# First loads in the head, another order of convolution and gate products, eight images without a loop

### Which function is being tuned?

```python
xz = conv1x1(input_f, in_w, in_b)
x, z = split(xz, 2, axis=1)
f1 = conv1x1(x, c1_w, c1_b)          # 256 channels, 32 x 32
f2 = conv2s2(f1, c2_w, c2_b)         # strided 2x2, 16 x 16
f3 = conv2s2(f2, c3_w, c3_b)         # strided 2x2, 8 x 8
# _ssm for each of f1, f2, f3, forwards and flipped, 16 states each:
xd = einsum('bdl,kd->blk', x, xw);  dts, Bs, Cs = xd[..., :8], xd[..., 8:24], xd[..., 24:]
delta = softplus(einsum('blr,dr->bld', dts, dtw) + dtb)
h = h * exp(delta * A) + delta * B * x      # step by step along the image
y = sum over the states of h * C, + x * D
out = conv1x1(y1 * silu(z), out_w, out_b)   # z is the gate
# then attention (8 heads, 1024 tokens) and the feed-forward layer, for each image
```

### Which lines change?

All eight images are written out one after the other: the loop, its barrier and its clearing of semaphores are gone, and the last image has no head and no group statistics for a next one (`if r < B - 1`). The first three C rows and C2 are loaded in the head (`first_loads`), ahead of the output stores; the first block waits for all four. The products of the first strided convolution stand in units 0 to 2, those of the second in 5 and 6; the gate groups move to units 5 to 8, 9 to 12, 20 to 23 and 24 to 26. The step sizes of item 1 go to banks 0 and 1 and are made in unit 0 rather than 2. One semaphore for four stores becomes four. Indentation that only follows the missing loop is left out below.

```diff
-TURN = 4
+TURN = B
 HEAD_RAISES = {..., "c_out": 16,
+               "c2_in": 16, "c_in_0": 16, "c_in_1": 16, "c_in_2": 16}
-CONV_AFTER = {_u: CONV_STEPS[4 * _u - 12:4 * _u - 8] for _u in range(3, 7)}
-CONV_AFTER |= {_u: CONV_STEPS[4 * _u - 16:4 * _u - 12] for _u in range(8, 12)}
-GATE_BANK = (2, 3, 2, 3)
-GATE_AFTER = ((8, 9, 10, 11), (20, 21, 22, 23), (29, 30, 31, 32), (31, 32, 33, 34))
-GATE_KEPT = (12, 24, 33, 35)
+CONV_AFTER = {0: CONV_STEPS[0:6], 1: CONV_STEPS[6:12], 2: CONV_STEPS[12:16], 5: CONV_STEPS[16:24], 6: CONV_STEPS[24:32]}
+GATE_BANK = (2, 3, 3, 2)
+GATE_AFTER = ((5, 6, 7, 8), (9, 10, 11, 12), (20, 21, 22, 23), (24, 25, 26, 26))
+GATE_KEPT = (9, 13, 24, 27)
...
 def first_steps(pe, s, half, j):
     elif j == 0:
-        pe.wait_ge(*s["step_act"](2))
-    mm = spread_dt(pe, 1, half, DT_BANK + j, 0, BANK, BANK * j)
+        pe.wait_ge(*s["rest_dve"](1))
+        pe.wait_ge(*s["xc_act"](1))
+    mm = spread_dt(pe, 1, half, (DT_BANK, 0)[half] + j, 0, BANK, BANK * j)
...
+def first_loads(sp, s):
+    store_c(sp, s["xc_act"](1), s["c_out"], 0, 0, L1)
+    sp.wait_ge(*s["c_out"](16))
+    sp.wait_ge(*s["sp_dve"](5))
+    for j in range(3):
+        c_row(sp, j, s[f"c_in_{j}"])
+    sp.dma_start(C2, t["c2"]).then_inc(s["c2_in"].sem, 16)
...
 # end of SyncE's part of the first block
-    store_c(sp, first["xc_act"](1), first["c_out"], 0, 0, L1)
-    sp.wait_ge(*first["c_out"](16))
+    first_loads(sp, first)
+    for name in ("c_in_0", "c_in_1", "c_in_2", "c2_in"):
+        sp.wait_ge(*first[name](16))
...
-with nc.Fori(0, B // TURN, hint_back_edge=True) as turn:
...
 # sync_image
-    if r:
-        sp.wait_ge(*head["sp_dve"].before())
-    for j in range(N_LOADS):
+    sp.dma_start(C3, t["c3"]).then_inc(c3_in.sem, 16)
+    for j in range(3, N_LOADS):
         load_c(j)
-        if j == 2:
-            sp.dma_start(C2, t["c2"]).then_inc(c23_in.sem, 16)
-            sp.dma_start(C3, t["c3"]).then_inc(c23_in.sem, 16)
...
     sp.wait_ge(*proj_pe(8))
-    load_ahead(sp, gn_next, t["x"][TURN * turn + r + 1])
+    if r < B - 1:
+        load_ahead(sp, gn_next, t["x"][r + 1])
     sp.dma_start(W2, t["fc2"]).then_inc(w2_in.sem, 16)
-    store_c(sp, head["xc_act"](1), head["c_out"], 0, 0, L1)
+    if r < B - 1:
+        first_loads(sp, head)
     for ct, done in ((0, 1), (2, 2), (1, 3), (3, 4)):
         sp.wait_ge(*fin_pool(done))
-        ... .then_inc(stored.sem, 16)
-    sp.wait_ge(*head["c_out"](16))
+        ... .then_inc(stored[ct].sem, 16)
...
 # tensor_image: waits of the gate groups, of unit 13 and of unit 27
-    pe.wait_ge(*(step_act((4, 6, 6)[n - 1]) if n else conv_act(2)))
+    pe.wait_ge(*(conv_act(2), conv_act(4), step_act(4), rest_dve(2))[n])
 if u == 13:
-    pe.wait_ge(*z_act(1))
+    pe.wait_ge(*z_act(2))
 elif u == N_STATE + 11:
-    pe.wait_ge(*z_act(2))
+    pe.wait_ge(*z_act(4))
...
+if r == B - 1:
+    pe.wait_ge(*w2_in(16))
+    for o in range(DT):
+        second_products(o, range(HT))
+    return
...
 # scalar_image
-    if u == 2:
-        steps(1)
+    if u == 0:
+        steps(1)
+    elif u == 2:
         exponential(1)
...
-    elif u == 7:
+    elif u == 4:
         keep_conv(0, 0)
         keep_conv(0, 1)
-        quad(1, 2)
-    elif u == 12:
+    elif u == 7:
         keep_conv(1, 0)
         keep_conv(1, 1)
+        quad(1, 2)
...
-nc.all_engine_barrier(sems_to_clear=range(min(s.sem.num for s in signals), max(s.sem.num for s in signals) + 1))
...
-    "x": w["x"].reshape(B, C, L1)[[*range(B), 0]],
+    "x": w["x"].reshape(B, C, L1),
```

More of the change, by code:

```diff
@@ L100 @@
 HEAD_RAISES = {"conv_pe": 4, "conv_act": 4, "xp_pe": 2, "dts_act": 2, "hi_act": 1, "xc_act": 1, "low_act": 2, "rest_dve": 1, "low_done": 1,
[L101 removed]
+               "dt_pe": 2, "step_act": 2, "exp_act": 1, "quad_act": 3, "sp_dve": 5, "c_out": 16,
+               "c2_in": 16, "c_in_0": 16, "c_in_1": 16, "c_in_2": 16}
 LEAD = 0.01414102567721349
@@ L342, in build @@
         x_in = signal("x_in", 32)
-        c23_in = signal("c23_in", 32)
+        c3_in = signal("c3_in", 16)
         proj_in = signal("proj_in", 16)
         w2_in = signal("w2_in", 16)
-        stored = signal("stored", 16 * CT)
+        stored = [signal(f"stored_{ct}", 16) for ct in range(CT)]
         gn_next = {name: signal(f"gn_{name}", n) for name, n in GN_RAISES.items()}
@@ L365, in build @@
         c_out = signal("c_out", 16 * 3)
-        c_in = [signal(f"c_in_{i}", 16 * len(range(i, N_LOADS, 3))) for i in range(3)]
+        c_in = [signal(f"c_in_{i}", 16 * len(range(i + 3, N_LOADS, 3))) for i in range(3)]
         b_rows = signal("b_rows", N_STEPS)
@@ L1738, in vector_image @@
                     group_stats(dve, gn_next)
-                    token_scale(1, first, first_cs)
+                token_scale(1, first, first_cs)
+                if r < B - 1:
                     group_deviations(dve, gn_next, GN_BANK)
-                    token_scale(1, second, second_cs)
-                    dve.wait_ge(*tn_dve(SCALED_AT[3]))
-                    for ct in (2, 3):
-                        nc.vector.tensor_tensor(T[:, ct, :], T[:, ct, :], TN[:, ct, :], ALU.add).then_inc(tokens_dve.sem, 1)
+                token_scale(1, second, second_cs)
@@ L1746, in vector_image @@
+                dve.wait_ge(*tn_dve(SCALED_AT[3]))
+                for ct in (2, 3):
+                    nc.vector.tensor_tensor(T[:, ct, :], T[:, ct, :], TN[:, ct, :], ALU.add).then_inc(tokens_dve.sem, 1)
+                if r < B - 1:
                     dve.wait_ge(*tokens_dve(2))
@@ L1750, in vector_image @@
                     vector_head(dve, head)
-                    for o in range(DT):
-                        dve.wait_ge(*fc2_pe(o + 1))
-                        nc.vector.scalar_tensor_tensor(out=DL[:, o, :], in0=LL[:, o, :], scalar=-0.5, in1=ps[:, FC2_BANKS[o], :],
-                                                       op0=ALU.mult, op1=ALU.add).then_inc(dl_dve.sem, 1)
-                        dve.wait_ge(*dl_dve(2 * o + 1))
-                        nc.vector.tensor_scalar(DL[:, o, :], DL[:, o, :], vec("fc2_b", o), 0.5, ALU.add, ALU.mult).then_inc(dl_dve.sem, 1)
@@ L1757, in vector_image @@
-                    if r == TURN - 1:
-                        dve.wait_ge(*head["low_done"](1))
-                        dve.wait_ge(*head["sp_dve"](5))
-                def gpsimd_image(pool, r):
-                    def softplus(i, part):
-                        s, half, cs, fs = ITEMS[i]
-                        k, width = 5 * (i - 1), cs.stop - cs.start
-                        p = SPP[:, 0:width]
-                        if part:
-                            pool.wait_ge(*sp_pool(k + part))
-                        if part < 3:
-                            pool.wait_ge(*exp_act(i))
-                            pool.wait_ge(*quad_act(6 * (i - 1) + 2 * part + 2))
-                            ins = nc.gpsimd.tensor_tensor(p, p if part else SPE[:, 0:width], SPQ[:, part % 2, 0:width], ALU.mult)
-                        elif part == 3:
-                            pool.wait_ge(*step_act(2 * i if i < 4 else 14))
-                            ins = nc.gpsimd.tensor_tensor(DELTA[i], DELTA[i], p, ALU.add)
-                        else:
-                            ins = nc.gpsimd.tensor_tensor(DU[i], DELTA[i], inputs(fs.start, width), ALU.mult)
-                        ins.then_inc(sp_pool.sem, 1)
-                    def low(part, u):
-                        src, cs, spl = X_PARTS[part]
-                        pool.wait_ge(*low_act(2 * part))
-                        pool.wait_ge(*weighed(u + 1))
-                        nc.gpsimd.tensor_tensor(SPL[64:96, spl], SPLR[64:96, cs], SPLT[64:96, cs], ALU.subtract).then_inc(low_done[part].sem, 1)
-                    for u in range(N_UNITS):
-                        g = GROUPS[u // N_STATE]
-                        j, at = c_load(u)
-                        pool.wait_ge(*c_in[j % 3](16 * (j // 3) + 16))
-                        if u in (N_STATE + 2, N_STATE + 11):
-                            pool.wait_ge(*low_done[1 if u == N_STATE + 2 else 2](1))
-                        pool.wait_ge(*scanned(STEP_AT[u + 1]))
-                        if u >= 3:
-                            pool.wait_ge(*summed(2 * (u - 2)))
-                        if g.level == 1:
-                            ins = nc.gpsimd.tensor_tensor(HC[u % 3], H[:, u % 3, :], CB[:, j % 3, :], ALU.mult)
-                        else:
-                            k = DIRS * DT
-                            c = CB[:, j % 3, at:at + g.n].unsqueeze(1).broadcast_to((P, k, g.n))
-                            hc, h = halved(HC[u % 3][:, 0:k * g.n], g.n), halved(H[:, u % 3, 0:k * g.n], g.n)
-                            ins = nc.gpsimd.tensor_tensor(hc, h, c, ALU.mult)
-                        ins.then_inc(weighed.sem, 1)
-                        for i, at in ((1, 4), (2, N_STATE + 5), (3, 2 * N_STATE + 4), (4, 3 * N_STATE + 5)):
-                            part, odd = divmod(u - at, 2)
```

(177 more changed lines are left out.)

1724 lines of the change are left out of this document (865 added, 859 removed).

### What did one profiled run look like?

The page is one execution under the profiler, slowest core; times in us unless marked ns, Lnnn a source line. Parts: engine busy times, 40 slices in busy tenths (PEclk is TensorE's granted clock), DMA queues, the critical chain, the costliest instruction groups (busy, mean ns, idle before and its releaser), DMA issues. The chain is left out here.

```text
span 6071.3 us, 51854 instructions
## 1 busy us (share of the span) xinstructions
PE 5471.7 (90%) x17808; PEld 2532.4 (42%) x17808; DVE 4449.1 (73%) x5825; ACT 2546.8 (42%) x3390; POOL 3231.5 (53%) x1508
## 2 busy tenths in 40 slices
PE   7889998899988999889988899888998889988899
PEld 3343443434434444344433444334443344443444
DVE  4986669766697666967679675896758957599674
ACT  3633345333453334533345343553435524355243
POOL 2854448444583545835458253683527725378252
PEclk8999999999999999999999999999999999999999
DMA  4410024100341003400033000330004300043001
GB/s 164 143 63 1 19 107 143 49 1 28 108 145 35 0 28 119 142 28 1 28 126 138 26 1 28 139 133 18 1 29 153 128 7 1 36 159 115 7 1 42
DMA packets 101734, 400.57 MB, mean 66 GB/s; under 512 B 11480, under 2 KB 12528, under 8 KB 96896
## 3 DMA queue, kind: packets, MB, share of 16 engines
q1 hardware_dynamic: 101472, 397.26, 18.3%
HBM read 379.16 MB, written 18.06 MB: 65 GB/s over the span
## 5 line engine op out<-in xcount | busy, mean ns | idle before, releaser
L1834 POOL TENSOR_TENSOR arena<-arena 128x1024 f32<-128x1024 f32 x448 | 1079.4, 2409 | 1158.4 <-ACT arena L1439 1105.2
L1797 POOL TENSOR_TENSOR arena<-arena 128x1024 f32<-128x1024 f32 x512 | 1206.0, 2359 | 446.9 <-DVE arena L1504 218.7
L1504 DVE TENSOR_TENSOR_SCAN arena<-arena,ps 128x512 f32<-128x512 f32 x1024 | 1270.5, 1241 | 5.6 <-POOL arena L1797 3.3
L853 PE MATMUL ps<-arena,ident 128*128 128x512 f32 x2048 | 995.1, 605 | 33.3 <-POOL arena L1797 33.3
L1255 ACT ACTIVATE arena<-arena,vecs 128x1024 f32<-128x1024 f32 x512 | 586.5, 1147 | 738.8 <-DVE arena L1504 635.4
L1439 ACT ACTIVATE arena<-ps 128x1024 f32<-128x1024 f32 x512 | 519.7, 1025 | 666.5 <-PE ps L1036 648.6
L1663 DVE TENSOR_REDUCE maxima<-ps 128x1 f32<-128x1024 f32 x512 | 607.7, 1221 | 247.1 <-PE ps L1013 242.4
L1034 PE MATMUL ps<-qk_parts 128*128 128x512 f32 x2048 | 621.9, 426 | 24.9 <-DVE arena L1676 14.8
L827 PE MATMUL ps<-scans,sel 96*128 96x512 bf16 x1024 | 359.9, 394 | 294.7 <-DVE arena L1504 275.5
L1484 DVE TENSOR_TENSOR ps<-scans,ps 128x512 f32<-128x512 f32 x768 | 519.4, 677 | 71.1 <-PE ps L827 64.1
L853 PEld LDWEIGHTS ps<-arena,ident 128*128 128x128 f32 x2048 | 391.6, 194 | 360.6 <-issue 260.2
(11 more groups left out here) (183 smaller groups left out, 7750.2 us busy)
## 6 DMA issues: line engine op xcount, KB each, us to landing
arena<-c_rows SPq DMA_DIRECT2D x552, 512.0 KB, 3.6
arena<-in_x SPq DMA_DIRECT2D x34, 1024.0 KB, 7.9
arena<-in_fc SPq DMA_DIRECT2D x8, 2048.0 KB, 12.5
out<-arena SPq DMA_DIRECT2D x32, 512.0 KB, 2.7
arena<-in_proj SPq DMA_DIRECT2D x9, 1024.0 KB, 4.8
scans<-in_c SPq DMA_DIRECT2D x8, 1024.0 KB, 8.5
arena<-in_c SPq DMA_DIRECT2D x8, 1024.0 KB, 10.5
scans<-in_fc SPq DMA_DIRECT2D x1, 4096.0 KB, 18.3
```

The costliest lines, as they stand in the source:

```text
L853: mm = pe.matmul(out, ident[:], HC[u % 3][:, BANK * k:BANK * k + BANK], start=False, stop=n == N_STATE - 1)
L1504: ins = nc.vector.tensor_tensor_scan(h[:, cs][:, w], DECAY[u % 2][:, cs][:, w], ring(t)[:, w], start, ALU.mult, ALU.add)
L1797: ins = nc.gpsimd.tensor_tensor(HC[u % 3], H[:, u % 3, :], CB[:, j % 3, :], ALU.mult)
L1834: nc.gpsimd.tensor_tensor(sums, PR[:, 0, :] if kt == 1 else sums, PR[:, i % 4, :], ALU.add).then_inc(den_pool.sem, 1)
```

### What were the times without the change?

| | before |
|---|---|
| median of 3 runs | 6076.16 us |
| profiled execution's own time | 6077.53 us |
| its span | 6071.3 us |
| mean granted TensorE clock | 0.972 of full |
| TensorE matmuls busy | 5471.7 us (90%), 17808 |
| VectorE busy | 4449.1 us (73%) |
| ScalarE busy | 2546.8 us (42%) |
| GpSimd busy | 3231.5 us (53%) |
| HBM read, written | 379.16 MB, 18.06 MB |

### Did it help?

Faster: a run takes 1.0% less time than it did.

The kernel after the change takes 6011.39 us (median of 4 runs, 6009.98 to 6012.88) against 6076.62 us for the one before (4 runs, 6072.97 to 6078.51): a ratio of 0.9895, with a 95% interval of 0.9879 to 0.9911, or 65.2 us less. The profiled execution took 6012.88 us, its span is 6011.1 us.

The account below looks back on a forecast made before the run. TensorE is busy 90% of the span, but the change was taken to act where VectorE's scans lead, at image edges and in the last tail. Terms -22.5 - 10 - 16 - 14 + 9 = -53.5 give about 6022 us, range 5998 to 6044.

Parts of the forecast that it names:

- Step 1: Last tail: without the head for an image nobody reads it shortens about 21.5 us, plus one for dropped group statistics.
- Step 2: Loop edge between fourth and fifth image: VectorE's 10.07 us wait for TensorE, held by barrier and clearing, goes: 10 us.
- Step 3: Six inner edges: C rows loaded after all stores cost VectorE 3.92 us against 1.24; 2.7 each, 16 us saved.
- Step 4: Strided convolution moved under units 0 to 2, thinner gate groups: 2 to 3 us an image, 20 us, 14 kept.
- Step 5: Start: first block waits for C rows and 1 MB weights, landing at 105 where scans formerly started about 96: +9 us.
- The strongest way to the other side: Step operations in unit 0 and gate waits at 13, 27 hold scans 8 us an image, about 6087 us; slower 0.03.

### Why was the prediction right, and which of its terms were off?

The forecast was 6022 us, within 5998 to 6044; measured were 6011.4 us. The saving was forecast as 53.5 us and is 65.2. The mechanisms named held, but the terms were not all of the right size: about 6 of the missing 11.7 us are the term of the inner edges, and 2.5 to 4.4 lie outside the span, in a term that the prediction didn't have.

**The main cause.** In the scans TensorE spreads a B row for each of VectorE's operations, GpSimd multiplies what VectorE has scanned by a C row that a DMA broadcasts from memory, and TensorE adds GpSimd's products up. The largest part of the gain is the opening of each image, its first 16 scans: over the eight images it went from 267.1 to 239.5 us. Before, the first three C rows of an image were issued only after the four output stores of the image before; GpSimd waited for them nine times, 40.7 us in all. TensorE takes its work in order, so its first sum, held by GpSimd, held the B rows behind it, and VectorE, which leads in the scans, stood still, for 3.92 us at the edge that the prediction read. With only these three rows put back behind the stores the kernel took 6040.7 us, 29.3 more than the kernel after the change, and each of the seven openings behind an edge was 5.3 us longer. The second part is the last head: with the unused head and statistics alone put back the kernel took 6035.8 us, 24.4 more. The loop's edge is the third: with a barrier and a clearing between the fourth and the fifth image, and no loop, it took 6022.9 us, 11.5 more.

**Step 1, the tail without the head that nobody reads, -22.5 us.** Right. The last image's stretch from the last hidden product on is 51.4 us before and 29.1 after, 22.3 us, and its hidden products are 0.9 us shorter without the statistics among them.

**Step 2, the edge at which the loop turned, -10 us.** Right in size: the time from VectorE's last operation of the fourth image to the first scan of the fifth went from 11.8 to 1.1 us. The prediction laid it to the barrier and the clearing. Without a loop but with both the edge is 11.1 us, so it is theirs and not the jump's; but 7.1 of the 11.8 us pass before the barrier, until the last output store has landed, and only 1.5 from there to the end of the clearing. A part was missing: the execution's own time is 4.3 to 6.2 us beyond its span with the loop and 1.8 without it. With the barriers but no loop it is 1.75, so this goes with the loop, by what mechanism the traces don't show.

**Step 3, C rows ahead of the stores at the six inner edges, -16 us.** The mechanism was right and this term was too small. I took 2.7 us an edge, the difference between two single waits of VectorE, one at an inner edge and one at the loop's edge. The whole opening of the six images behind inner edges was 33.5 to 35.5 us, 206.0 in all, and becomes 29.9 each, 26.4 less, of which some 5 belong to the places of the products (0.8 us an image): about 22 us. With the old places kept, putting the rows late costs 24.5 us (6042.4 against 6017.9) over seven edges. A wait of 0.60 us just before the one I read, and the differences between edges, were left out; one edge is a sample of one.

**Step 4, other places for the convolution and gate products, -14 us.** Right in the stages: the scans grow by 16.4 us over eight images when the old places are put back. The extra waits I feared from gate results awaited in the unit that keeps them (a unit is two scans) do not show: units 8 to 15, with the first of these waits, took 30.7 us before and 30.4 after, and the stretch with the second, units 16 to 31, 58.0 to 58.3 us in both. In the total the same edit costs only 6.5 us (6017.9 against 6011.4), or some 10 when each of the two is set against the kernel before as timed beside it (6073.0 and 6076.6): attention and the stretch before it, which it doesn't touch, came out 9.5 us shorter in that kernel. How much of the 65.2 us is due to the places is not settled.

**Step 5, given back at the start, because the first block waits for the C rows and the convolution weights C2, +9 us.** Right in size: the first scan comes at 108.2 us instead of 98.5, and VectorE is idle for 9.62 us while C2 lands. Yet it is hardly a price of waiting in the first block. When the block no longer waits, the scans start 9.1 us sooner, but 6.7 of these are lost again, since TensorE meets the first convolution product in unit 0 and holds the B rows behind it until C2 is there; that kernel took 6013.0 us. The price is that of needing C2 at unit 0 of the first image.

**The strongest way to the other side** was that the step operations pulled into unit 0 on ScalarE and the waits at units 13 and 27 hold the scans, for 8 us an image. All eight openings take 29.9 us, and the stretches with these two units take no longer than before, so they cost nothing that shows.

TensorE's order is what links three of these steps. The Trainium skill, PSUM — Partial Sum Buffer, section Engine vs sequencer instructions, says that matmuls start and complete in program order. The traces agree: when the first image doesn't wait for C2 in its first block, the B row behind six convolution steps comes only when these are done, and VectorE is idle for 5.66 us.

For the jump itself the Trainium skill, Runtime: NRT & Kernel Launch, section Instruction fetch mechanics, says that a taken branch to a target outside the two pages at hand has to wait until the page of the target is fetched. Here the edge with the loop was 11.8 us and that without it, with the same barrier, 11.1: such a wait and the jump together cost 0.7 us at most inside the span.

### What carries over to other kernels?

Where an engine takes its work in order, as TensorE does here, a late load costs through everything that stands behind its user: look for an engine waiting on a DMA at the opening of each stage, and issue that load ahead of stores that don't need to be first. Fillers belong where the in-order engine has no late input ahead of them and where it would be idle; the new places that spared 0.8 us in each opening with early rows cost 1.3 us with late ones. Size such a term from the whole opening at every edge, and not from one wait at one edge.

### What did the runs show of the hardware?

A change of some microseconds in one stage came with shifts of about as much in untouched stages. In the eight traces attention, from its first to its last maximum, took 215.6 to 216.1 us in 49 of the 64 images, with a mean granted clock of 0.94 of full in its first 31 us; 217.2 to 217.5 us in 3, at 0.89; and 218.9 to 219.2 us in 12, at 0.83. For the rest of attention it was full in every image. Of the 12 long ones the kernel after has two, those with late rows or with the old places have none, and the kernel whose first block doesn't wait has four. The windows of the kernel after (length, busy time and count of TensorE, its weight loads, VectorE, ScalarE and GpSimd, then granted clock, DMA share, GB/s) cover the first 31 us of attention, first in image 2, where it took 219.0 us, then in image 1 (215.9):

```profile
1962.00:1993.00 31.00, 26.90 (x78) 11.95 (x79) 15.15 (x17) 5.89 (x7) 5.41 (x3) 0.83 0.00 1
1225.00:1256.00 31.00, 26.89 (x92) 11.80 (x93) 17.15 (x19) 6.99 (x9) 7.51 (x4) 0.94 0.00 1
```

TensorE is busy for the same 26.9 us in both, but gets 78 matmuls done in one and 92 in the other, at a mean granted clock of 0.83 and 0.94. The 3.1 us between the two images are close to 11 hundredths of 31 us, 3.4, so they go with the granted clock, which is at 1.2 rather than 2.4 GHz for a longer part of the first window. What keeps it down for longer in one image than in the other wasn't tried.

The opening shows the clock too. Windows at an inner edge, first of the kernel before, from 2334 on, then of the kernel after, from 2326 on:

```profile
2334.00:2347.50 13.50, 7.71 (x10) 2.75 (x11) 10.02 (x12) 8.41 (x8) 8.03 (x4) 0.50 0.93 346
```

```profile
2326.00:2340.00 14.00, 12.36 (x47) 7.90 (x46) 13.31 (x17) 9.17 (x9) 11.13 (x5) 1.00 0.62 225
```

Before, TensorE was busy for 7.71 of 13.5 us and was granted half clock; after, with the convolution products in units 0 and 1, it was busy for 12.36 of 14 us at full clock. With the old places and early rows the opening still took only 30.4 to 31.2 us, with a mean granted clock of 0.83 over it at this edge; so what the lower clock cost there is at most the 0.8 us an image by which that kernel's opening is longer.
